# A recommender tower's layer sums folded on ScalarE and VectorE; x0 stored by longer runs, two transposes moved

## The edit

ScalarE copies one half of each layer's sums to the other half of the partitions (`move`), and VectorE adds the halves, so that layers 0 and 1 are stacked on 128 partitions and layer 2 stands above the 16 dense inputs (`fold`, into `top`). The first top layer then takes two products for each of its four blocks, 8 in all, where it took 16. For tiles 1 to 3 the transposes become eight products that leave the dimensions in another order, so that x0 is stored in four DMAs of 2 KB runs instead of three of 512 bytes. Tile 2 is transposed before position 1 of layer 2 (pair 2), and tile 3 before position 3 (pair 4), instead of position 5. In the diff, context and the declarations of semaphores are left out.

```diff
-TRANSPOSE_AT, DENSE_AT, MLP3_AT = 5, 4, 1
+TRANSPOSE_AT, DENSE_AT, MLP3_AT = {2: 1, 3: 3}, 4, 1
...
         zin = sb("zin", [P, 3, P])
-        dense_t = sb("dense_t", [DENSE, P])
+        moved = sb("moved", [P, 2, P])
+        top = sb("top", [P, 2, P])
         h1 = sb("h1", [P, M1, P])
...
         wl = sb("wl", [P, 2, KT, HID])
-        wt1 = sb("wt1", [P, 3, TOP1])
-        wt1d = sb("wt1d", [DENSE, TOP1])
+        wt1 = sb("wt1", [P, TOP1])
+        wt1e = sb("wt1e", [HID + DENSE, TOP1])
         wt2 = sb("wt2", [P, M1, TOP2])
...
             def load_top():
-                for c in range(2):
-                    sp.dma_start(wt1[HID * c:HID * (c + 1), :, :], w_top1[0:3 * HID, :].rearrange("(l k) n -> k l n", l=3)).then_inc(wt_loaded, 16)
-                sp.dma_start(wt1d[:, :], w_top1[3 * HID:3 * HID + DENSE, :]).then_inc(wt_loaded, 16)
+                sp.dma_start(wt1[:, :], w_top1[0:2 * HID, :]).then_inc(wt_loaded, 16)
+                sp.dma_start(wt1e[:, :], w_top1[2 * HID:3 * HID + DENSE, :]).then_inc(wt_loaded, 16)
                 sp.dma_start(wt2[:, :, :], w_top2.rearrange("(t p) n -> p t n", p=P)).then_inc(wt_loaded, 16)
...
-            sp.wait_ge(x0_stored, 16 * STORES)
+            sp.wait_ge(x0_stored, 16 * FIRST_STORES)
             for c in FIRST_LOADS:
...
                 if p % 2 == 0:
-                    sp.wait_ge(x0_stored, 16 * STORES * (p // 2 + 1))
+                    sp.wait_ge(x0_stored, 16 * (FIRST_STORES + STORES * (p // 2)))
                 sp.wait_ge(z_made, JOBS[0, p - 1].units[-1].index + 1)
...
                     n += 1
-                    for job in hooks.get(n, ()):
-                        sums(*job)
+                    if n in hooks:
+                        hooks[n]()
+            def fold(n, part):
+                if part == 0:
+                    dve.wait_ge(moved_ready, 3 * n - 1)
+                    dve.wait_ge(zin_ready, 3 * n - 1)
+                    if n > 1:
+                        dve.wait_ge(h1_mm, n - 1)
+                    dve.tensor_tensor(out=top[0:HID, 0, :], in0=zin[0:HID, 0, :], in1=moved[0:HID, 0, :], op=ALU.add)
+                    dve.tensor_tensor(out=top[HID:P, 0, :], in0=zin[HID:P, 1, :], in1=moved[HID:P, 0, :], op=ALU.add).then_inc(top_ready, 1)
+                else:
+                    dve.wait_ge(moved_ready, 3 * n)
+                    dve.wait_ge(zin_ready, 3 * n)
+                    dve.tensor_tensor(out=top[0:HID, 1, :], in0=zin[0:HID, 2, :], in1=moved[0:HID, 1, :], op=ALU.add).then_inc(top_ready, 1)
...
             for p in range(PAIRS - 2):
-                layer_units(1, p, hooks={3: [(2, p - 1)]} if p > 0 else {})
+                layer_units(1, p, hooks={3: lambda: sums(2, p - 1), 4: lambda: fold(p // 2, 0), 6: lambda: fold(p // 2, 1)} if p > 0 and p % 2 == 0 else {})
                 l0(p + 1)
-                layer_units(2, p, hooks={2: [(1, p)], 5: [(0, p + 1)]})
+                layer_units(2, p, hooks={2: lambda: sums(1, p), 5: lambda: sums(0, p + 1)})
             p = PAIRS - 2
-            layer_units(1, p, hooks={3: [(2, p - 1)]})
+            layer_units(1, p, hooks={3: lambda: sums(2, p - 1), 4: lambda: fold(p // 2, 0)})
+            fold(p // 2, 1)
             l0(p + 1)
-            layer_units(2, p, 0, LATE, hooks={2: [(1, p)]})
-            layer_units(1, p + 1, hooks={2: [(0, p + 1)]})
+            layer_units(2, p, 0, LATE)
+            layer_units(1, p + 1, hooks={2: lambda: sums(0, p + 1)})
             layer_units(2, p, LATE, UNITS)
-            layer_units(2, p + 1, hooks={1: [(1, p + 1)], 2: [(2, p)]})
+            layer_units(2, p + 1, hooks={1: lambda: sums(1, p + 1), 3: lambda: fold(TILES, 0)})
             sums(2, p + 1)
+            fold(TILES, 1)
...
                 act.wait_ge(x0t_ready, tile + 1)
-                base = tile * X0ROWS * ROW
+                base, rest = tile * X0ROWS * ROW, X0ROWS - 2 * FIELDS
+                if tile == 0:
+                    for row in (0, FIELDS):
+                        act.dma_start(bass.AP(x0_dram, base + row * ROW, [[P, P], [8 * ROW, 4], [1, P]]), x0t[:, :, :]).then_inc(x0_stored, 16)
+                    act.dma_start(bass.AP(x0_dram, base + 2 * FIELDS * ROW, [[P, rest * DIM], [1, P]]), x0t[0:rest * DIM, 0, :]).then_inc(x0_stored, 16)
+                    return
                 for row in (0, FIELDS):
-                    act.dma_start(bass.AP(x0_dram, base + row * ROW, [[P, P], [8 * ROW, 4], [1, P]]), x0t[:, :, :]).then_inc(x0_stored, 16)
-                rest = X0ROWS - 2 * FIELDS
-                act.dma_start(bass.AP(x0_dram, base + 2 * FIELDS * ROW, [[P, rest * DIM], [1, P]]), x0t[0:rest * DIM, 0, :]).then_inc(x0_stored, 16)
+                    act.dma_start(bass.AP(x0_dram, base + row * ROW, [[CH, 2], [PC, 2 * FIELDS], [1, CH]]),
+                                  x0t.rearrange("p q b -> p (q b)")).then_inc(x0_stored, 16)
+                for up in range(2):
+                    act.dma_start(bass.AP(x0_dram, base + 2 * FIELDS * ROW + up * CH, [[PC, 2 * rest], [1, CH]]),
+                                  x0t[HID * up:HID * up + 2 * rest, :, :].rearrange("p q b -> p (q b)")).then_inc(x0_stored, 16)
...
                 act.wait_ge(x0_transposed, tile + 1)
-                act.wait_ge(x0_stored, 16 * STORES * tile)
+                act.wait_ge(x0_stored, 16 * (FIRST_STORES + STORES * (tile - 1)))
                 act.activation(x0t[:, :, :], t_ps[:, :, :], ACT.Copy).then_inc(x0t_ready, 1)
+            def move(n, layer):
+                act.wait_ge(zin_ready, 3 * (n - 1) + layer + 1)
+                if layer == 0 and n > 1:
+                    act.wait_ge(top_ready, 2 * (n - 1))
+                to, from_ = (slice(HID, P), slice(0, HID)) if layer == 1 else (slice(0, HID), slice(HID, P))
+                act.activation(moved[to, layer // 2, :], zin[from_, layer, :], ACT.Copy).then_inc(moved_ready, 1)
...
                 if n == 1:
-                    act.wait_ge(wt_loaded, 7 * 16)
+                    act.wait_ge(wt_loaded, 6 * 16)
                 for m in range(M1):
...
                     act.wait_ge(h1_mm, t)
-                act.activation(dense_t[:, :], m_ps[0:DENSE, 1, :], ACT.Copy).then_inc(dense_ready, 1)
+                act.activation(top[HID:HID + DENSE, 1, :], m_ps[0:DENSE, 1, :], ACT.Copy).then_inc(dense_ready, 1)
...
                     dense(t)
+                    move(t + 1, 0)
+                else:
+                    move(t + 1, 1)
+                    move(t + 1, 2)
             p, t = PAIRS - 2, TILES - 1
...
             top3(t)
+            move(TILES, 0)
+            move(TILES, 1)
             evac(2, p + 1)
+            move(TILES, 2)
             top1(TILES)
...
                 pe.wait_ge(x0t_ready, tile)
+                if tile > 0:
+                    for n in range(DIM // 2):
+                        d = 4 * (n % 2) + n // 2
+                        op = pe.matmul(t_ps[HID * (d // 4):HID * (d // 4 + 1), d % 4, :], emb[:, tile % 2, d:FIELDS * DIM:DIM // 2], ident[:, :],
+                                       start=True, stop=True)
+                    op.then_inc(x0_transposed, 1)
+                    return
                 for q in range(4):
...
                 pe.wait_ge(y_copied, n - 1)
-                pe.wait_ge(zin_ready, 3 * n - 1)
+                pe.wait_ge(top_ready, 2 * n - 1)
+                for m in range(M1):
+                    pe.matmul(m_ps[:, m, :], wt1[:, P * m:P * (m + 1)], top[:, 0, :], start=m == 0, stop=False, skip_group_check=True)
+            def mlp1_end(n):
                 pe.wait_ge(dense_ready, n)
+                pe.wait_ge(top_ready, 2 * n)
+                for m in range(M1):
+                    op = pe.matmul(m_ps[:, m, :], wt1e[:, P * m:P * (m + 1)], top[0:HID + DENSE, 1, :], start=False, stop=True, skip_group_check=True)
+                op.then_inc(h1_mm, 1)
+            def mlp1(n):
+                pe.wait_ge(dense_ready, n)
+                pe.wait_ge(top_ready, 2 * n)
+                if n == 1:
+                    pe.wait_ge(wt_loaded, 6 * 16)
                 for m in range(M1):
                     cols = slice(P * m, P * (m + 1))
-                    pe.matmul(m_ps[:, m, :], wt1d[:, cols], dense_t[:, :], start=m == 0, stop=False, skip_group_check=True)
-                    for lay in range(2):
-                        pe.matmul(m_ps[:, m, :], wt1[:, lay, cols], zin[:, lay, :], start=False, stop=False, skip_group_check=True)
-
-            def mlp1_end(n):
-                pe.wait_ge(zin_ready, 3 * n)
-                for m in range(M1):
-                    op = pe.matmul(m_ps[:, m, :], wt1[:, 2, P * m:P * (m + 1)], zin[:, 2, :], start=False, stop=True, skip_group_check=True)
-                op.then_inc(h1_mm, 1)
-
-            def mlp1(n):
-                pe.wait_ge(zin_ready, 3 * n)
-                pe.wait_ge(dense_ready, n)
-                if n == 1:
-                    pe.wait_ge(wt_loaded, 7 * 16)
-                for m in range(M1):
```

(12 more changed lines are left out.)

## What the kernel has to compute

```python
e = jnp.stack([tbl_0[ids[:, 0]], ..., tbl_31[ids[:, 31]]], axis=1)     # (512, 32, 16)
xk = x0 = e
for W in (W0, W1, W2):                                                  # (32, hk_1, 64)
    xk = relu(einsum('bmd,bhd,mhk->bkd', x0, xk, W))
    outs.append(sum(xk, axis=2))
z = concatenate(outs, axis=1)                                           # (512, 192)
h = concatenate([z, dense_ctx], axis=1)                                 # (512, 208)
h = maximum(h @ W_top1 + b_top1, 0)                                     # 512 wide
h = maximum(h @ W_top2 + b_top2, 0)                                     # 256 wide
y = h @ W_top3
```

## Where the time went without the edit

| what | value |
|---|---|
| median of 3 runs | 375.78 us (375.56 to 376.06) |
| the profiled execution, its own time | 375.35 us |
| its span in the trace | 373.5 us |
| TensorE matmul busy | 337.8 us (90%) |
| VectorE busy | 298.7 us (80%) |
| GpSimd busy | 293.5 us (79%) |
| ScalarE busy | 106.6 us (29%) |
| DMA, mean rate over the span | 209 GB/s |
| chain that ended last | TensorE 53%, GpSimd 19%, DMA 8%, VectorE 7% |

### Profiler output for the unedited kernel

The page is one execution under the profiler, slowest core; times in us unless marked ns, Lnnn a source line. Parts: engine busy times, 40 slices in busy tenths (PEclk is TensorE's granted clock), DMA queues, the critical chain, the costliest instruction groups (busy, mean ns, idle before and its releaser), DMA issues.

```text
span 373.5 us, 4537 instructions
## 1 busy us (share of the span) xinstructions
PE 337.8 (90%) x1774; PEld 142.9 (38%) x1774; DVE 298.7 (80%) x169; ACT 106.6 (29%) x207; POOL 293.5 (79%) x159
## 2 busy tenths in 40 slices
PE   5776878998997699999997899999998999998996
PEld 5666622332321133533341234433422344332445
DVE  6961159889985999899959999899689988995810
ACT  0002224247005500561037002630291016405102
POOL 5777787779988999889988998898366954699740
PEclk9896999999999999999999999999999999999999
DMA  6796999999799999999799999997999999900000
GB/s 151 180 275 172 216 256 251 250 214 278 204 246 248 248 256 259 252 246 239 185 243 241 249 251 260 260 261 194 246 248 247 249 250 251 252 26 1 0 2 0
DMA packets 42009, 78.03 MB, mean 209 GB/s; under 512 B 16227, under 2 KB 24688, under 8 KB 41922
## 3 DMA queue, kind: packets, MB, share of 16 engines
q1 hardware_dynamic: 23962, 71.44, 77.6%
q10 hardware_dynamic: 14346, 5.36, 5.8%
q0 software_dynamic: 3680, 0.95, 2.2%
HBM read 75.56 MB, written 5.35 MB: 217 GB/s over the span
## 4 chain that ended last, share of the span: by engine, by line
PE 53%; POOL 19%; issue 8%; DMA 8%; DVE 7%; ACT 3%; SPq 1%; ACTq 0%; DVEq 0%
PE y_ps L658 43%; POOL emb L374 10%; POOL pz L397 9%; DMA ring<-x_dram 6%; DVE z L451 4%; PE m_ps L745 2%; PE m_ps L736 2%; ACT x_ps L521 2%; DMA emb<-in_tbl,idx 1%; DVE z L424 1%; ACT xdup L527 1%; DVE z L447 1%; PE x_ps L678 1%; PE m_ps L737 1%; PE t_ps L688 1%
## 5 line engine op out<-in xcount | busy, mean ns | idle before, releaser
L451 DVE TENSOR_TENSOR z<-x_ps,ring 128x2048 f32<-128x2048 f32 x83 | 184.2, 2280 | 4.2 <-PE y_ps L658 3.5
L397 POOL TENSOR_TENSOR pz<-xdup,ring 128x2048 f32<-128x2048 f32 x36 | 163.2, 4567 | 29.0 <-ACT xdup L527 21.3
L658 PE MATMUL y_ps<-z,wl 128*64 128x512 f32 x736 | 168.9, 595 | 12.1 <-DVE z L451 6.0
L374 POOL DMA_INDIRECT emb<-in_tbl,idx x115 | 129.4, 1125 | 36.5 <-issue 34.1
L658 PEld LDWEIGHTS y_ps<-z,wl 128*64 128x64 f32 x736 | 51.0, 137 | 115.9 <-issue 99.9
L424 DVE TENSOR_TENSOR z<-left,ring 128x2048 f32<-128x2048 f32 (+1 forms) x24 | 49.5, 2080 | 32.6 <-DMA ring<-x_dram 16.8
L658 PE MATMUL y_ps<-pz,wl 128*64 128x512 f32 x288 | 68.2, 594 | 1.8 <-POOL pz L397 1.7
L521 ACT ACTIVATE x_ps<-y_ps 64x512 f32<-64x512 f32 x64 | 36.5, 570 | 90.8 <-PE y_ps L658 90.0
L658 PE MATMUL y_ps<-z,w0s 128*64 128x512 f32 x160 | 36.9, 598 | 6.6 <-DVE z L424 6.6
L658 PEld LDWEIGHTS y_ps<-pz,wl 128*64 128x64 f32 x288 | 20.1, 137 | 44.4 <-issue 34.5
L527 ACT ACTIVATE xdup<-y_ps 64x512 f32<-64x512 f32 x60 | 35.5, 591 | 0.9
(11 more groups left out here) (59 smaller groups left out, 122.6 us busy)
## 6 DMA issues: line engine op xcount, KB each, us to landing
ring<-x_dram SPq DMA_DIRECT2D x122, 512.0 KB, 16.5
left<-x_dram SPq DMA_DIRECT2D x7, 512.0 KB, 13.2
x_dram<-x0t ACTq DMA_DIRECT2D x8, 256.0 KB, 3.3
emb<-in_tbl,idx POOLq DMA_INDIRECT x115, 7.6
w_h<-in_L_rec_W ACTq DMA_DIRECT2D x2, 512.0 KB, 12.5
wl<-w_h SPq DMA_DIRECT2D x4, 256.0 KB
wt<-in_W_top SPq DMA_DIRECT2D x2, 384.0 KB, 6.6
w_h<-in_L_rec_W ACTq DMA_DIRECT2D x2, 336.0 KB, 15.3
```

The source lines that it names most:

```text
L374: pool.indirect_dma_start(out=emb[:, tile % 2, DIM * t:DIM * (t + 1)], out_offset=None, in_=tables[t], in_offset=bass.IndirectOffsetOnAxis ...
L397: pool.tensor_tensor(out=pz[:, unit.index % PZR, :, :], in0=xdup[:, source.spread, None, :].broadcast_to([P, UNIT, PC]), in1=ring[:, slot, ...
L451: op = dve.tensor_tensor(out=z[:, unit.index % ZR, :, :], in0=x_ps[:, source.spread, None, :].broadcast_to([P, UNIT, PC]), in1=ring[:, slo ...
L658: op = pe.matmul(y_ps[HID * c:HID * (c + 1), bank, :], weights, products[:, CH * c:CH * (c + 1)], start=start, stop=stop)
```

## A guess before measuring

TensorE was taken to bound most of the span, waiting in stretches on GpSimd or VectorE. The terms -2.7 - 0.8 + 1.0 - 1.2 + 0.2 gave -3.5 us, so 372.3 us, range 369.3 to 375.2 us.

## On the chip

Change in run time: +8.1%.

The changed kernel takes 405.99 us (402.9 to 408.55, 4 runs) against 375.67 us for the kernel before on the same chip: ratio 1.0811, 95% interval 1.0729 to 1.0892. It is 30 us slower, where 372.3 us was forecast. Some executions of a kernel take some per cent longer than its fastest ones; the ratios here leave those out, and the medians and ranges contain them.

What follows compares the result with a forecast made beforehand.

Steps and rivals of the forecast that it cites:

- an earlier store and longer runs: Store of x0 ahead of pair 4: its loads were to begin sooner, -1.2 us.
- strongest way to slower: TensorE stands before tile 3's transposes, later stages move 2.5 us or more, pair 6's saving goes: 377.0 us; slower had 0.11.
- The first top layer in pair 6: On TensorE, sixteen records were to take about 2.1 us, 3.0 us less; most reaches the end: -2.7 us.
- VectorE's new adds and the longer transposes: The other additions to the kernel's work, forecast together as +0.2 us.
- The end: Last top layer: shorter first part ends before the sums; move and add cost 0.6 us: -0.8 us.
- The sooner transposes: Pair 4: tile 3's transposes wait for the last gather to land, +1.0 us after what later idle time absorbs.

## Review

### Why the prediction was wrong

**The main cause: the new store of x0 leaves most DMA engines idle.** Its large DMAs have an access pattern with a first dimension of 2 where the old ones had 128. The store of tile 2 then ran at about 50 GB/s with 13.3% of 16 engines busy, 2.1 of them. With this store as the only change (and the transposes it needs) the kernel took 416.5 us; the kernel before took 384.1 us on the same chip (376.7 us in its fastest run). With each large store cut into two DMAs of first dimension 64, the same 2 KB runs and the same bytes, the changed kernel took 381.7 us there. With the old store and transposes put back in the changed kernel it was 383.3 us. The Trainium skill (DMA: Bandwidth & Descriptors, "Why a DMA increments its semaphore by 16 and not by 1") says that a DMA uses the largest number of engines up to 16 that divides the slowest dimension of both its access patterns, which gives two here and 16 for the cut stores. The share of 2.1 engines agrees, and so does the cure.

**How it reached the end.** ScalarE stood 13.9 us at tile 1 issuing two DMAs of 8 KB behind the large ones, and TensorE 13.5 us behind ScalarE's ReLU. At tile 3 SyncE held the next tile's loads 22.5 us for the store (13.0 us before), and TensorE's next layer 0 waited 9.7 us for VectorE, whose first two products for it came late and took 6.5 and 6.6 us beside GpSimd's multiplications instead of 2.3 us. The start of that layer moved 12.1 us further back than before, the start after tile 1's store 14.1 us, of which the next stage gave 8.0 us back. Behind both waits of TensorE the granted clock was 0.50 to 0.51 (1.2 GHz) for some microseconds; over the whole kernel TensorE was busy 338.3 us for 1746 records, and 327.5 us for as many in the kernel in which the store was cut and the adds read PSUM (mean granted clock 0.941 and 0.972).

**The step that failed.** The prediction said that an earlier store and longer runs let pair 4's loads begin sooner, -1.2 us. In the changed kernel the store itself became slow and cost about 30 us. The prediction looked at the length of the runs and not at how the pattern's dimensions were reordered with it, and it had no rival in which the store itself became slow: its strongest way to slower was a stall at tile 3's transposes, to 377.0 us. Nor do the 1.2 us appear with a quick store: with the store cut and the adds reading PSUM, x0 of tile 2 was stored 8.9 us sooner than before the change and VectorE began pair 4's products 2.3 us sooner (185.9 against 188.2 us), but TensorE's layer 0 of pair 4 began at 194.9 us against 194.2 us.

**The first top layer in pair 6, forecast as -2.7 us at the end.** The layer did shrink, from 5.1 to 2.0 us, but the stage became 7.4 us longer. The prediction put VectorE's new adds and the longer transposes at +0.2 us together. Two adds of 0.27 to 0.3 us took 2.3 and 4.5 us, until GpSimd's running multiplication had ended; with the store cut and these adds left, the stage from layer 0 of pair 6 to that of pair 7 was 41.3 us, against 40.4 us before the change. With the store cut, and ScalarE's copies put in PSUM so that the adds read one operand there, all adds took 0.26 to 0.29 us, that stage 34.6 us, and the time fell from 382.4 to 375.6 us (one wait of ScalarE was added with it). The Trainium skill (SBUF — State Buffer, "SBUF: two separate sides") says that VectorE operations with two SBUF inputs and a GpSimd operation that reads SBUF exclude each other for a whole instruction; the trace agrees, 0.27 against 4.51 us under the same GpSimd series.

**The end, forecast as -0.8 us.** The first part of the last top layer did shrink, from 4.0 to 1.2 us, and the second then waited 2.4 us for the sums instead of following at once. From the end of the last sum to the last part it took 0.9 us, estimated at 0.6. After that wait the granted clock was 0.58 and then 0.50 (1.2 GHz) until 401.6 us, and the stretch from the last contraction to the end was 12.1 us against 11.6. In the kernel with cut stores and adds from PSUM the clock stayed at 1.00 behind the same wait, eight records took 1.1 us as before the change, and that stretch was 11.1 us: the term was real there, at -0.5 us. The place of the adds' operands doesn't decide the clock: with the store cut and the adds left in SBUF, one profiled execution had 1.00 behind this wait of 2.36 us and 11.1 us to the end, and another of the same kernel 0.70, then 0.50, and 12.1 us. What decides it stays open.

**The sooner transposes, forecast as +1.0 us for the wait on the gathers.** The wait was there: 3.1 us at tile 2 in the changed kernel, 5.2 us at tile 3 with the store cut. It does not cost its length in the kernel's time. With the store cut and the transposes late again the kernel took 384.8 us, not less than the 382.4 us with the sooner ones. In the two traces the stage that had the wait (layer 0 of pair 5 to that of pair 6) is 8.1 us shorter with the late places, and the stages from pair 1 to 5 and from 6 to 7 are 8.2 us longer; behind the kernel's start VectorE then waited 13.1 us for loads instead of 2.1 us, which fits but is not shown to be the reason.

**What is left.** With the store cut and the adds reading PSUM, the change takes 0.9992 of the time before (95% interval 0.9948 to 1.0036): no measured gain. TensorE's 3.1 us per tile are saved in the stage and waited for in the next: layer 0 of pair 5 came 6.0 us sooner after that of pair 4 than before the change (35.9 against 41.9 us), and layer 0 of pair 6 then 7.9 us later (42.9 against 35.0 us), with a wait of 5.4 us for GpSimd's gathers between. GpSimd's gathers make 26% of the chain that ended last there, against 10% before, and GpSimd as a whole holds as much of it as TensorE (37% each; 19% and 53% before). How much of that comes from the gathers and how much from the loads stays open, as does why ScalarE's small DMAs were held 13.9 us at tile 1 and only 6.5 and 7.9 us at tiles 2 and 3.

### What to carry to other kernels

When a store or a load is rewritten for longer runs, read the first dimension of its patterns as well as the run: here 2 cost about 30 us, and 64, with the DMA cut in two, did not. A DMA share of a tenth with only one transfer in flight is the sign in the profile. Before small work is given to VectorE, look at what GpSimd does at that moment: an add with both operands in SBUF can last as long as GpSimd's whole instruction, and one operand in PSUM avoided it here (0.27 against 2.3 us, 0.29 against 4.5 us). Look then at the next instruction with two operands in SBUF, which may take over the wait.

### What the runs showed that was not expected

- Two 8 KB DMAs issued behind two large ones of first dimension 2 held ScalarE for 13.9 us (16.2 us with the store alone), though the large ones were issued in 1.14 us. With first dimension 64 the same two took 0.84 us.
- Eight matmuls (16 records) that do the work of four transposes took 1.1 to 1.2 us, where they didn't wait, and those took 0.63 to 0.66 us, less than the twofold that their number suggests.
- A wait of 5.2 us on TensorE ahead of the sooner transposes cost nothing at the end that these runs can show.
- VectorE's products with both operands in SBUF, not only the small adds, were held by GpSimd's multiplications: 6.5 us instead of 2.28 us in the changed kernel, and 5.8 us for the first product behind the adds once those read PSUM.
